# Five chunks rotated on VectorE instead of four, projection units in halves, and the first stack loaded head by head

### What does this kernel compute?

```python
def _apply_rope(x, sin2, cos2):
    x_even, x_odd = (x[..., 0::2], x[..., 1::2])
    rot = jnp.stack([-x_odd, x_even], axis=-1).reshape(x.shape)
    return x * cos2 + rot * sin2
q, k, v = proj(Wq, bq), proj(Wk, bk), proj(Wv, bv)      # x @ W + b, by heads
q, k = _apply_rope(q, sin2, cos2), _apply_rope(k, sin2, cos2)
attn = softmax(einsum('bhqd,bhkd->bhqk', q, k) / sqrt(16))
out = einsum('bhqk,bhkd->bhqd', attn, v) @ Wo + bo
x = layernorm(x + out)
# ternary_quant: in groups of 64 weights, clip(round(w / mean|w|), -1, 1) * mean|w|
gate, up = split(x @ ternary_quant(w_gate_up).T)
x = layernorm(x + rms_norm(silu(gate) * up) @ ternary_quant(w_proj).T)
```

### What does the change do?

- VectorE also projects and rotates chunk 4 (after chunk 3's remainders); GpSimd rotates chunks 5 to 7. The odd half of each remainder goes from GpSimd to VectorE, which subtracts both halves in one instruction.
- There are 15 units instead of 17, and each is issued in halves, at other places: six halves between the 24 maximum tiles, the rest between the score tiles of step 0.
- The first stack is loaded head by head, its own semaphore for each; the second to fourth stack are issued later, with stores between.
- ScalarE's prologue has another order, and it takes the two identity casts from VectorE.
- Late chunks come a step or more earlier; the ternary work runs in steps 1 to 12 instead of 3 to 14.

```diff
-TERN_STEP = 3
+TERN_STEP = 1
-UNIT_SLOTS = {-27: 9, -21: 10, -17: 11, -10: 12}
-LATE_UNITS = {0: 13, 3: 14, 4: 15, 7: 16}
+ROUNDS = NOW + 1
+UNITS = 15
+UNIT_SLOTS = {-30: (8, 0), -27: (8, 1), -24: (9, 0), -21: (9, 1), -16: (10, 0), -11: (10, 1)}
+LATE_SLOTS = {(0, 1): (11, 0), (1, 3): (11, 1), (3, 0): (12, 0), (3, 3): (12, 1), (4, 0): (13, 0), (4, 3): (13, 1),
+              (7, 1): (14, 0)}
+LATE_OUT = {1: 11, 3: 12, 4: 13, 7: 14}
...
+        def load_first(eng, a, h):
+            stack = (qst, kst)[a]
+            for first, *parts, count in RUNS:
+                eng.dma_start(stack[HD * first:HD * (first + count), 0, h],
+                              scratch[a, BLOCKS[0], parts[a]:parts[a] + count].rearrange("r (d h) t -> (r d) h t", h=BH)
+                              [:, h, :]).then_inc(first_staged[h], 16)
...
# SyncE's queue
-            load_stack(0, BLOCKS[0], (0,))
-            load_stack(1, BLOCKS[0])
-            load_stack(2, BLOCKS[0])
+            load_first(sp, 0, 0)
+            load_first(sp, 0, 1)
+            load_first(sp, 1, 1)
             sp.dma_start(wraw_p...)
+            load_stack(1, BLOCKS[0])
+            store_parts(4)
+            load_stack(2, BLOCKS[0])
+            store_parts(5)
+            move_rows(0, 0, 0)
             load_stack(3, BLOCKS[0])
-            move_rows(0, 0, 0)
-            store_parts(4)
...
# TensorE
-            early_unit(0)
+            early_unit(0, 0)
             project_now(2)
-            early_unit(1)
+            early_unit(0, 1)
             project_now(3)
-            for j in range(2, 9):
-                early_unit(j)
-            pe.wait_ge(proj_used, NOW)
+            for half in range(2):
+                early_unit(1, half)
+            project_now(4)
+            for j in range(2, 8):
+                for half in range(2):
+                    early_unit(j, half)
+            pe.wait_ge(proj_used, ROUNDS)
...
# ScalarE
-            for n in range(NOW - 1):
-                high_part(n)
-                mid_part(n)
-                for j in ((), (0,), (1, 2))[n]:
-                    evacuate(j)
-            evacuate(3)
+            high_part(0)
+            mid_part(0)
+            high_part(1)
+            mid_part(1)
+            evacuate(0)
+            high_part(2)
+            evacuate(1)
+            mid_part(2)
             for e in range(2):       # high parts of chunk 3
...
-            evacuate(4)
+            evacuate(2)
             for e in range(2):       # mid parts of chunk 3
...
-            evacuate(5)
+            evacuate(3)
+            act.wait_ge(ld_eye, 16)
+            for square in (eyeb, eyeh):
+                act.activation(square[:], eyef[:], ACT.Copy).then_inc(consts, 1)
+            evacuate(4)
             for m in range(4):
                 act.wait_ge(stored[m], 16)
...
+            load_first(act, 1, 0)
+            evacuate(5)
+            high_part(4)
+            evacuate(6)
+            mid_part(4)
+            evacuate(7)
+            for e in range(2):
+                high_late(5, e)
+            cast_weights(0)
+            evacuate(8)
+            for e in range(2):
+                mid_late(5, e)
+            evacuate(9)
+            cast_weights(1)
+            cast_weights(2)
+            copy_rows(0, 0)
+            evacuate(10)
+            cast_weights(3)
...
# VectorE
-                dve.tensor_tensor(r[:, 1, 0], r[:, 0, 0], part[n][:, HIGH[n % 2], 0], ALU.subtract).then_inc(rest, 1)
+                dve.tensor_tensor(r[:, 1], r[:, 0], part[n % 4][:, HIGH[n % 2]], ALU.subtract).then_inc(rest, 1)
...
-            for n in range(NOW):
+            for n in range(ROUNDS):
+                if n == NOW:
+                    last_remainders()
...
-            last_remainders()
-            dve.wait_ge(ld_eye, 16)
-            dve.tensor_copy(eyeb[:], eyef[:]).then_inc(consts, 1)
-            dve.tensor_copy(eyeh[:], eyef[:]).then_inc(consts, 1)
+            less_high(NOW)
...
# GpSimd, ahead of step 0
             for n in range(NOW - 1):
-                rest_odd_part(n)
                 low_part(n)
...
-            for e in range(2):
-                late_term(4, e)
-            late_rotate(4)
-            late_remainder(4)
-            split_max(0, 0)
-            low_part(4)
             for e in range(2):
                 late_term(5, e)
             late_rotate(5)
+            low_part(4)
+            late_remainder(5)
+            low_part(5)
+            split_max(0, 0)
+            for e in range(2):
+                late_term(6, e)
+            late_rotate(6)
```

More of the change, by code:

```diff
@@ L226, in layer @@
         staged = [sem(f"staged{u}") for u in range(BUFS)]
+        first_staged = [sem(f"first_staged{h}") for h in range(2)]
         sc_ready, sc_used = sem("sc_ready"), sem("sc_used")
@@ L259, in rot_of, with rounded @@
         def rot_of(n):
-            return rot[n % 3] if n < NOW else rot[3]
+            return rot[n % 3] if n < ROUNDS else rot[3]
+        def rounded(n):
+            return n + 1 if n < NOW - 1 else NOW + 1 if n == NOW - 1 else NOW + 2 + 2 * (n - NOW)
         def unit_bank(j):
-            return bank(6 + j % 2 if j < 13 else 7)
+            return bank(6 + j % 2 if j < 11 else 7)
         def turn_of(m):
@@ L399, in move_rows, with load_stack @@
                 sp.dma_start(qst[KROWS:KROWS + MROWS, k, h, :], nmT[:, h]).then_inc(mrow[h], 16)
-            def load_stack(k, block, operands=(0, 1)):
-                for a in operands:
-                    stack = (qst, kst)[a]
+            def load_stack(k, block):
+                for a, stack in enumerate((qst, kst)):
                     for first, *parts, count in RUNS:
@@ L534, in project_now, with early_unit @@
                     project_qk(n, e, projected[n % 2 * 2 + e]).then_inc(proj, 1)
[L536 to L541, removed]
+            def early_unit(j, half):
+                out_bank = unit_bank(j)
+                if half == 0:
+                    ge(pe, unit_used, j - 1 if j < 12 else j)
+                    if j > 10:
+                        pe.wait_ge(rows_copied, {11: 1, 12: 2, 13: 2, 14: 3}[j])
+                if j < 4 or 10 <= j < 14:
+                    n = j if j < 4 else j - 6
+                    t = 2 * n + half
+                    pe.wait_ge(ld_v, 16)
+                    pe.wait_ge(ld_xT[n // 2], 16)
                     for kt in range(KT):
-                        mm = pe.matmul(out_bank[:, g * D:(g + 1) * D], xT[:, t // 4, kt, t % 4 * P:(t % 4 + 1) * P],
+                        mm = pe.matmul(out_bank[:, half * D:(half + 1) * D], xT[:, t // 4, kt, t % 4 * P:(t % 4 + 1) * P],
                                        wv[:, kt, :], start=(kt == 0), stop=(kt == KT - 1))
[L545 to L555, removed]
+                elif j < 10:
+                    n, e = ROUNDS + (j - 4) // 2, (j - 4) % 2
+                    pe.wait_ge(ld_xT[n // 2], 16)
+                    pe.wait_ge(ld_w[n % 2], 16)
+                    mm = pe.matmul(out_bank, wqk[:, n % 2, half, e * P:(e + 1) * P], xT[:, n // 2, half, :],
+                                   start=(half == 0), stop=(half == 1))
+                else:
                     pe.wait_ge(ld_wo, 16)
@@ L559, in early_unit @@
                         mm = pe.matmul(out_bank[:, 0:D], bvx[:, kt, :], wo[:, kt, :], start=(kt == 0), stop=(kt == KT - 1))
+                if half == 1 or j == UNITS - 1:
                     mm.then_inc(unit, 1)
-                else:
-                    project_qk(NOW + (j - 4) // 2, (j - 4) % 2, out_bank).then_inc(unit, 1)
             def max_scores(i, k, m, at):
@@ L568, in max_scores @@
                 kk = (k + d) % BUFS
-                if m % TILES == 0:
-                    pe.wait_ge(staged[kk], 16 * 2 * len(RUNS) * (at(d) + 1))
+                if kk == 0 and at(d) == 0:
+                    if m % (TILES // 2) == 0:
+                        pe.wait_ge(first_staged[h], 16 * 2 * len(RUNS))
+                elif m % TILES == 0:
+                    pe.wait_ge(staged[kk], 16 * 2 * len(RUNS) * (at(d) + (kk > 0)))
                 ge(pe, sc_used, TILES * i + (TILES + m - tile_before(m) + 1))
@@ L735, in step @@
                                 values(i - 1, (k - 1) % BUFS, ST - 1)
+                        if i == 0 and (s, g) in LATE_SLOTS:
+                            early_unit(*LATE_SLOTS[s, g])
                     if s == turn_slot(i, 1) and exists(i):
@@ L801, in high_part @@
                 act.wait_ge(rotated_odd, n + 1)
-                act.activation(two(part[n][:, HIGH[n % 2]]), two(rot_of(n)[:, 0]), ACT.Copy).then_inc(high, 1)
+                if n >= 4:
+                    act.wait_ge(stored[n % 4], 16)
+                    act.wait_ge(stored_rest[n % 4], 16)
+                act.activation(two(part[n % 4][:, HIGH[n % 2]]), two(rot_of(n)[:, 0]), ACT.Copy).then_inc(high, 1)
             def mid_part(n):
-                act.wait_ge(rest, n + 1)
-                act.wait_ge(rest_odd, n + 1)
```

(49 more changed lines are left out.)

46 lines of the change are left out of this document (13 added, 33 removed).

### What does the profiler show before the change?

One profiled execution on the slowest core, in us unless ns is written; L12 is line 12 of the kernel. 1 busy time (PEld: TensorE's weight loads), 2 busy tenths in 40 slices (PEclk: granted clock), 3 DMA queues, 4 the chain that ended last, 5 costly groups with the idle time before them and its releaser, 6 DMA issues.

```text
span 556.2 us, 8901 instructions
## 1 busy us (share of the span) xinstructions
PE 528.9 (95%) x2864; PEld 203.4 (37%) x2864; DVE 448.2 (81%) x826; ACT 400.0 (72%) x731; POOL 227.0 (41%) x414
## 2 busy tenths in 40 slices
PE   8876899999999999999999999999999999999994
PEld 3532433322322333333323333232323345566553
DVE  3924888888989889899898998989984348899976
ACT  6442447898888887887888878788788766565562
POOL 0561613755433336444364353553432112344333
PEclk9997999999999999999999999999999999999999
DMA  8989300232252520220212302110410018766763
GB/s 280 269 183 237 85 2 0 64 68 64 64 119 63 163 62 11 59 67 10 63 25 46 67 7 62 36 36 10 103 31 6 12 22 125 140 136 129 124 136 91
DMA packets 64942, 45.55 MB, mean 82 GB/s; under 512 B 44928, under 2 KB 58496, under 8 KB 64896
## 3 DMA queue, kind: packets, MB, share of 16 engines
q1 hardware_dynamic: 64752, 44.59, 35.5%
q10 hardware_dynamic: 144, 0.39, 0.4%
HBM read 24.32 MB, written 8.52 MB: 59 GB/s over the span
## 4 chain that ended last, share of the span: by engine, by line
PE 74%; DVE 11%; DMA 5%; issue 3%; ACT 3%; POOL 2%; SPq 0%; DVEq 0%; ACTq 0%; POOLq 0%
PE psum L605 22%; PE psum L589 21%; PE psum L572 19%; PE psum L526 4%; DVE mx L1010 2%; DMA probs<-probs 2%; PE psum L691 2%; PE psum L543 2%; DVE stage L1123 2%; DVE probs L1131 2%; PE psum L674 1%; DMA stage<-nmT 1%; DMA stage<-qk_parts 1%; DVE st L1105 1%; DVE stage L1103 1%
## 5 line engine op out<-in xcount | busy, mean ns | idle before, releaser
L1010 DVE TENSOR_REDUCE mx<-psum 128x1 f32<-128x512 f32 x512 | 320.0, 683 | 54.1 <-PE psum L572 52.4
L920 ACT ACTIVATE probs<-psum 128x512 f32<-128x512 f32 x512 | 273.5, 597 | 63.9 <-PE psum L589 62.8
L572 PE MATMUL psum<-stage 96*128 96x512 bf16 x512 | 193.0, 384 | 6.5 <-DVE mx L1010 3.2
L589 PE MATMUL psum<-stage 99*128 99x512 bf16 x512 | 192.4, 382 | 2.2 <-ACT probs L920 1.6
L605 PE MATMUL psum<-probs,vst 128*32 128x512 f32 x1024 | 140.5, 605 | 0.0
L589 PEld LDWEIGHTS psum<-stage 99*128 99x128 bf16 x512 | 49.5, 97 | 151.0 <-ACT probs L920 92.3
L572 PEld LDWEIGHTS psum<-stage 96*128 96x128 bf16 x512 | 49.6, 98 | 73.3 <-DVE mx L1010 40.9
L691 PE MATMUL psum<-wT,stage 128*128 128x512 bf16 x256 | 58.2, 379 | 0.6 <-DVE stage L1123 0.6
L1303 POOL TENSOR_TENSOR tq<-tsign 128x512 bf16<-128x512 bf16 x12 | 13.9, 1157 | 73.7 <-ACT tsign L938 73.7
L605 PEld LDWEIGHTS psum<-probs,vst 128*32 128x32 f32 x1024 | 20.7, 108 | 45.8 <-ACT probs L920 32.1
L913 ACT ACTIVATE stage<-stage 128x1024 bf16<-128x1024 f32 x16 | 16.9, 1056 | 26.7 <-DVE stage L1123 26.6
(11 more groups left out here) (109 smaller groups left out, 493.5 us busy)
## 6 DMA issues: line engine op xcount, KB each, us to landing
stage<-qk_parts SPq DMA_DIRECT2D x31, 192.0 KB, 3.5
stage<-qk_parts SPq DMA_DIRECT2D x31, 128.0 KB, 3.4
qk_parts<-part SPq DMA_DIRECT2D x8, 384.0 KB, 4.5
qk_parts<-wT SPq DMA_DIRECT2D x8, 384.0 KB, 4.4
early<-x_t SPq DMA_DIRECT2D x4, 512.0 KB, 7.6
attn<-w_gu SPq DMA_DIRECT2D x1, 2048.0 KB, 13.5
attn<-osb SPq DMA_DIRECT2D x64, 32.0 KB, 1.9
resid<-x SPq DMA_DIRECT2D x2, 1024.0 KB, 6.8
```

The source lines that it names most:

```text
L572: pe.matmul(scores[turn_of(m)], qst[0:KROWS, kk, h, t * P:(t + 1) * P], kst[0:KROWS, kk, h, half * CH:(half + 1) * CH], start=True, stop=T ...
L589: pe.matmul(scoresT[bank_of(i, m)], kst[0:KROWS + MROWS, kk, h, key * P:(key + 1) * P], qst[0:KROWS + MROWS, kk, h, c * CH:(c + 1) * CH], ...
L920: act.activation(probs[:, m % 8, :], scoresT[bank_of(i, m)], ACT.Exp, scale=SCALE).then_inc(exp_done, 1)
L1010: dve.tensor_reduce(mx[:, h, c // 2, c % 2:c % 2 + 1], scores[turn_of(m)], AX_X, ALU.max).then_inc(sc_used, 1)
```

### How long did it take before?

| | before |
|---|---|
| median of 3 runs | 556.95 us |
| the profiled execution, its span | 558.02 us, 556.2 us |
| PE, DVE, ACT, POOL busy in the span | 95%, 81%, 72%, 41% |
| mean granted TensorE clock | 0.992 |
| first maximum tile (L572) begins | 45.37 us |
| first transposed score tile (L589) begins | 65.11 us |
| chain that ended last: PE, DVE, DMA, ACT | 74%, 11%, 5%, 3% |

### Faster or slower?

The kernel now needs 0.82% less time.

The changed kernel takes 552.3 us (median of 9 runs, 549.61 to 553.7) against 556.95 us (9 runs): ratio 0.9918, 95% interval 0.9896 to 0.9939, so 4.65 us less. The forecast was 551.0 us, in a range of 547.5 to 554.5. The profiled execution took 553.62 us, with a span of 551.8 us against 556.2 of the kernel before, at nearly the same mean granted clock (0.993 and 0.992).

The account below looks back on a forecast made before the run. TensorE was taken as the limit from about 90 us, so only time lost earlier could be won: 1.5 + 2 + 3 - 0.5 = 6.0 us, giving 551.0 us from 556.95, range 547.5 to 554.5 us.

Parts of the forecast that it names:

- Earlier last store: Prologue: ScalarE takes the fourth chunk's high parts before V units; last store net about 1.5 us earlier, landing still 3.92 us.
- Half the stack: Wait for the first stack, 6.12 us: only one head is needed for the first tile, an estimated 2 us less.
- A shorter phase of 24 maximum tiles: Ahead of step 0: halved units, three instead of four, let score tiles nearly cover each; 3 us off 19.7 us.
- Ternary work: Moved to step 1, on GpSimd and ScalarE, off the limit: 0 us.
- ScalarE's extra casts: Step 0: two weight casts of about 1 us each on ScalarE, which may give back 0.5 us.
- What is won there should stay won: From about 90 us on: TensorE's work is the same in amount, so time won earlier should last.
- The other side: Strongest counter-case: new ScalarE and GpSimd queues stall steps 0 and 1 by 8 us together, giving 559 us.

Follow-up runs that it names:

- second pair: The kernel before and the changed kernel, each profiled once more with nothing altered: 556.94 us (1 run) and 552.12 us.

### Why was the prediction nearly right, and which step missed?

**The main cause.** The kernel became faster, 552.3 us for 556.95, because TensorE, which is the limit from about 90 us on (busy 29.92 of 30 us from 90 to 120), stands idle 5.5 us less in the first 90 us (81.5 us busy for 76.0, in two profiles with the same 6.8 us at 1.2 GHz) with the same work to do. Three waits ahead of attention became shorter: for the last store of the first four chunks, for the load of the first stack behind it, and for the phase in which 24 score tiles are reduced to row maxima ahead of step 0.

Four parts of the change bring this about together. With whole projection units between the maximum tiles instead of halves, both heads in each transfer of the first stack, one V unit evacuated by ScalarE ahead of the fourth chunk's high parts again, and the ternary work from step 3, all at once, the kernel took 558.27 us, 6 us more than the change and more than the kernel before. So the fifth chunk, which TensorE now projects and VectorE rotates ahead of attention, and the rest of the change gain nothing at the end of the kernel by themselves. Undone alone the four cost 1.3, 0.8, 0.7 and 0.1 to 0.3 us by the medians, each of which is certain to 1.0 to 1.6 us: only the first stands out of the noise, and narrowly, and no single part makes the gain. The load and the evacuation undone together cost 2.2 us.

The sum of these is 3 us short of the joint run. Part of it has a likely reason, argued and not tested: the changed kernel has a new wait of 1.0 to 1.7 us for the moved row maxima ahead of step 0, and the kernels with whole units or the whole stack have none, so a part undone alone first uses up that wait. In single profiles, which also differ in their clock, the first score tile of step 0 is 2.2, 0.7 and 0.7 us later with the first three parts undone one by one, and 4.35 us with all four undone. The rest isn't settled.

A part of the gain is the clock's. The mean granted clock was 0.995 in 14 runs of the changed kernel and 0.990 in 33 of the kernel before. Among the runs at 0.991 to 0.993 the medians are 553.6 us (5 runs) and 557.2 us (14 runs), 3.6 us apart; an estimate from these is that about 1 us of the 4.65 goes with the clock.

**Earlier last store, 1.5 us forecast: right in size.** The last store landed 1.2 us earlier in the first pair of profiles (before and after the change) and 1.8 in the second. It was issued 1.64 us earlier (32.58 for 34.22 us) in the first pair, but was 4.33 us on the way, where the forecast left it at 3.92. ScalarE no longer waited for a V unit ahead of the fourth chunk's high parts, and the wider remainders on VectorE took back part of it (1.22 us each for 0.7 to 0.9), as argued.

**Half the stack, 2 us forecast: right in mechanism, unsteady in size.** From the landing of the last store to the first maximum tile it took 7.2 us before in the first pair and 5.7 after, 7.3 and 4.4 in the second, which is 1.5 and 2.9 us less. In the first profile of the change a projection unit at the low clock hid the load (3.68 us; 1.98 at the full clock in the second), and the first maximum tile began at 42.64 us; in the second it began at 40.06 us, 3.0 us behind the last issue, where the whole stack had taken 6.12. With both heads in each transfer again the kernel was 0.8 us slower, within the uncertainty.

**A shorter phase of 24 maximum tiles, 3 us forecast: right in size in the first pair, and there partly by luck.** The phase went from 19.7 us to 16.4 in the first pair and from 19.4 to 17.8 in the second. Before the change the low clock lay on a projection unit within the phase (3.41 us for 1.72, which is 1.7 of the 3.35 us won; in the second pair 3.18, which is 1.5 of 1.6); in the first profile of the change it lay on the unit just ahead of the phase, and was charged to the load. The phase did not come to the 15 us of its reductions, as two waits appeared that the prediction did not look for. The row maxima are moved for step 0 behind the stores and stack loads now queued ahead of them, 3.7 to 4.3 us on the way in the four profiles that wait for them, and TensorE stood 1.0 to 1.7 us for them. And in the second profile of the change VectorE began its first reduction 1.17 us behind the first tile, as the remainder of the fifth chunk stood ahead of it. What the halves alone give is 1.3 us, by the kernel with whole units. Together the three terms make 6.1 us in the first pair and 6.3 in the second.

**Ternary work, 0 forecast; ScalarE's extra casts, 0.5 us of loss forecast: neither could be told.** With the ternary work from step 3 again the kernel was 0.1 to 0.3 us slower, within the uncertainty, and the traces of steps 14 and 15 do not separate the kernels. The loss to the casts can't be told from the clock: in the first profile the lead fell by 0.56 us between the first score tile of step 0 and the eighth row copy, with 3.4 us at the low clock from 59.6 us on; in the second, without a low stretch there, it grew by 0.7.

**"What is won there should stay won": the step that missed.** The sum of 6.0 us was there when the feed-forward part began, a lead of 6.22 us, and 4.4 us were left at the end of the span. From the first low half to the end, the feed-forward part took 98.2, 98.3 and 98.4 us in three profiles of the code before, and 99.2 to 100.1 us in all eight with the change or most of it, though its own code is the same in all. What is longer is the landing of a transposing transfer near the end (4.5 to 4.8 us from issue in all eight, where 3.2 us is the chain's figure for such a transfer near the end of the three others): TensorE waits 1.2 to 1.5 us for it, and the last two low halves lie 4.6 to 5.0 us apart instead of 3.38. That is 1.5 of the 1.8 us that the part grew in the first pair. Why is open. After the change a 16 KB instruction packet falls into that transfer, before it none falls there; 48 empty instructions on TensorE at the start of the kernel before did not move its packet (547.4 us), so the suspicion could not be tested.

**The other side.** The stalls of 8 us in steps 0 and 1 from the new queues did not come: the lead of 6.08 us at step 0's first score tile was still 5.5 us at the eighth row copy, in step 3.

### What carries over to other kernels?

Waits in a row that feed each other (last store, first load, the units around the first tiles) should be changed together and judged together: here each cost 1.3 us or less undone alone and all four of them 6. Where the granted clock varies between executions, compare profiles with the same amount of low clock, or the runs with the same mean, before a phase is called shorter. A gain ahead of the limiting stage has to be followed by milestones to the end of the trace, as untouched code can run 1.5 us longer when its surroundings move. When a new order of a transfer queue is made, look for the small transfer that now stands behind the large ones.

### What did the runs show of the hardware?

- **VectorE waits for a GpSimd instruction that runs.** These rows of the changed kernel's timeline show it:

```profile
34.00 2.35 POOL L1273 TENSOR_TENSOR early<-resid,early 128x1024 f32<-128x1024 f32 x1 [1.18 <-ACT resid L816]
35.05 1.85 DVE L1038 TENSOR_TENSOR probs<-probs 128x512 f32<-128x512 f32 x1
36.82 0.68 DVE L1039 TENSOR_TENSOR probs<-probs 128x512 f32<-128x512 f32 x1
39.15 2.35 POOL L1273 TENSOR_TENSOR early<-resid,early 128x1024 f32<-128x1024 f32 x1 [2.80 <-ACT resid L816]
40.05 2.53 DVE L1008 TENSOR_TENSOR probs<-probs,part 128x1024 f32<-128x1024 f32 x1 [2.55 <-ACT part L831]
41.58 2.13 POOL L1279 TENSOR_TENSOR early<-early 128x512 f32<-128x512 f32 x1
43.66 1.26 POOL L1280 TENSOR_TENSOR early<-early 128x512 f32<-128x512 f32 x1
```

  The same operation takes 1.85 us beside GpSimd (whose instruction ends at 36.35) and 0.68 us without it; the remainder that VectorE took over from GpSimd takes 2.53 us instead of 1.22. It goes the other way too: GpSimd's next instruction takes 2.13 us beside that remainder, and its like after it 1.26. The 13 reductions from PSUM at 45.31 us run at 0.61 us each, while GpSimd is busy for most of that time. The Trainium skill, page "SBUF — State Buffer", section "Who interferes with whom", says that a VectorE instruction with two inputs in SBUF contends with a GpSimd instruction that reads SBUF, over a pair of ports that is locked exclusively, and that a `tensor_reduce` on trn2 never contends. This trace agrees with the first (GpSimd ends at 36.35 us, and the VectorE operation begun at 35.05 ends 0.55 us later), and with the second for reductions whose source is PSUM. In this execution it cost nothing: the remainder ended at 42.58 us, with the first maximum tile begun at 42.64. In the second profile of the changed kernel the first tile began at 40.06 us and the remainder ended at 41.31, so there the lengthened remainder held the first reduction back.
- **The granted clock fell at other times in executions of one code.** 6.8 us at 1.2 GHz up to 70 us in one profile of the changed kernel, none in the other; 6.8, 10.2 and 13.8 us in the three with the code before. In the code before the first score tile of step 0 came at 65.11 us with 6.8 us of low clock and at 65.16 with 13.8: the additional low stretch lay where TensorE waited for others, and cost nothing. On a unit that others wait for it does cost: 3.68 us for 1.98.
